# Preparing three FFN weights inside the last iterations of attention, in a gated cross-attention and quantised-FFN block

## What was changed

Only the four attention weights are loaded and turned in the preparation, each in a bank of its own, Wo first, so that the bias rows can be made right behind the second weight. The loads of the first batch's context and x are issued ahead of the weights. The three FFN weights are loaded into buffers of batches that are finished (parts of q_stack and k_stack), in iteration B + 1. Their quantisation (DVE), transposes (PE) and copies (ACT, DVE) are put in slots of iterations B + 1 to B + 3, through two PSUM banks. For w_gate and w_up each partition now scales by its own maximum; for w_down, which needs one for all partitions, the maxima are turned into a row and the largest is spread again, both by TensorE. GpSimd has no part in the weights any more.

```diff
--- before.py
+++ after.py
@@ -84,7 +84,7 @@
     eng.wait_ge(sems[batch.buf], batch.rnd * 16 + 16)
 
 
-def prepare(nc, dram, w, banks, keep):
+def prepare(nc, dram, x, ctx_in, w, banks, keep):
...
-        attn = ("Wq", "Wk", "Wv", "Wo")
-        ffn = ("w_gate", "w_up", "w_down")
+        attn = ("Wo", "Wk", "Wq", "Wv")
+        rows_x = x.rearrange("b (t p) d -> b p t d", p=P)
+        rows_c = ctx_in.rearrange("b (t p) d -> b p t d", p=P)
         nat = {n: sb(f"nat_{n}", [P, T * D]) for n in attn}
-        nat.update({n: sb(f"nat_{n}", [P, I * D // P]) for n in ffn})
...
+            sp.dma_start(keep["c_in"][:], rows_c[0]).then_inc(keep["c_loaded"], 16)
+            sp.dma_start(keep["x_in"][:], rows_x[0]).then_inc(keep["x_loaded"], 16)
+            for n in attn:
+                sp.dma_start(nat[n][:].rearrange("p (o i) -> p o i", o=T),
                              w[n].rearrange("(o p) i -> p o i", p=P)).then_inc(nat_in[n], 16)
-                if n == ffn[0]:
+                if n == attn[0]:
                     sp.dma_start(bo_row[:], w["bo"].rearrange("(a n) -> a n", a=1)).then_inc(bias_in, 16)
...
-            steps = 0
-            banks_used = len(attn)
-            for m, n in enumerate(ffn):
-                def step(ins):
-                    ins.then_inc(dve_step, 1)
-                dve.wait_ge(nat_in[n], 16)
-                blocks = nat[n][:].rearrange("p (k i) -> p k i", i=BLOCK)
-                spread = [P, nblk, BLOCK]
-
-                step(nc.vector.tensor_reduce(wabs[:], blocks, X, ALU.max, apply_absolute_value=True))
-                dve.wait_ge(dve_step, steps + 1)
-                step(nc.vector.tensor_scalar(wscale[:], wabs[:], 1.0 / WQMAX, EPS_Q, ALU.mult, ALU.max))
-                dve.wait_ge(dve_step, steps + 2)
-                step(nc.vector.reciprocal(winv[:], wscale[:]))
-                nc.vector.tensor_reduce(smax[:, 2 * m:2 * m + 1], wscale[:], X, ALU.max).then_inc(scales_max, 1)
-                dve.wait_ge(dve_step, steps + 3)
-
-                step(nc.vector.tensor_tensor(wround[:].rearrange("p (k i) -> p k i", i=BLOCK), blocks,
-                                             winv[:].unsqueeze(2).to_broadcast(spread), ALU.mult))
-
-                dve.wait_ge(scales_spread, m + 1)
-                largest = smax[:, 2 * m + 1:2 * m + 2]
-                step(nc.vector.tensor_scalar(keep["unscale"][:, m:m + 1], largest, 1.0 / WTOP, None, ALU.mult))
-                dve.wait_ge(dve_step, steps + 5)
-                step(nc.vector.reciprocal(smax[:, 2 * m:2 * m + 1], keep["unscale"][:, m:m + 1]))
-                dve.wait_ge(dve_step, steps + 6)
-                step(nc.vector.tensor_scalar(wscale[:], wscale[:], smax[:, 2 * m:2 * m + 1], None, ALU.mult))
-                dve.wait_ge(dve_step, steps + 7)
-                nc.vector.tensor_tensor(blocks, wround[:].rearrange("p (k i) -> p k i", i=BLOCK),
-                                        wscale[:].unsqueeze(2).to_broadcast(spread), ALU.mult)\
-                    .then_inc(weight_quantised, 1)
-                steps += 7
-                dve.wait_ge(weight_quantised, m + 1)
-                for k in range(banks_used, banks_used + nat[n].shape[1] // (4 * P)):
-
-                    dve.wait_ge(bank_copied, k + 1)
-                    _, _, _, dst, rows = plan[k][0]
-                    at = place(plan[k])
-                    nc.vector.tensor_tensor(dst[1][:, at:at + 4 * P], banks[k % 4][:], dst[0][:, at:at + 4 * P],
-                                            ALU.subtract).then_inc(low_parts, 1)
-                banks_used = k + 1
-            dve.wait_ge(low_parts, len(plan) - len(attn))
+            dve.wait_ge(ones_set, 7)
 
         @block.gpsimd
         def _(pool):
-            for m in range(len(ffn)):
-                pool.wait_ge(scales_max, m + 1)
-                nc.gpsimd.partition_all_reduce(smax[:, 2 * m + 1:2 * m + 2], smax[:, 2 * m:2 * m + 1], P, RMAX)\
-                    .then_inc(scales_spread, 1)
-                if m < 2:
-                    src, dst = ((brow, brest), (brest, brest2))[m]
-                    pool.wait_ge(part_step, 2 * m + 1)
-                    nc.gpsimd.tensor_tensor(dst[:], src[:], bpart[:, m, :], ALU.subtract).then_inc(part_step, 1)
+            for m, (src, dst) in enumerate(((brow, brest), (brest, brest2))):
+                pool.wait_ge(part_step, 2 * m + 1)
+                nc.gpsimd.tensor_tensor(dst[:], src[:], bpart[:, m, :], ALU.subtract).then_inc(part_step, 1)
 
...
+                if k == 1:
                     pe.wait_ge(bias_in, 112)
-                    pe.wait_ge(bank_copied, len(attn))
...
+                if k == 1:
                     act.wait_ge(out_bias_made, 1)
                     nc.scalar.activation(bpart[:, 0, :], banks[5][0:1, 0:D], ACT.Copy)
                     nc.scalar.activation(brow[:], banks[5][0:1, 0:D], ACT.Copy).then_inc(part_step, 1)
-                if k > len(attn) + 2 and k <= len(attn) + 4:
-                    m = k - len(attn) - 2
...
+        ffn = ("w_gate", "w_up", "w_down")
+        WCOLS, GROUPS = I * D // P, 3
+        nblk = WCOLS // BLOCK
+        nat = {n: t[:].rearrange("p h t -> p (h t)").bitcast(F32)[:, 0:WCOLS]
+               for n, t in zip(ffn, (q_stack[2], k_stack[2], q_stack[0]))}
+        wround = parts["q"][:].rearrange("p k t -> p (k t)").bitcast(I16)
+        wabs, wscale, winv = (sb(n, [P, nblk]) for n in ("wabs", "wscale", "winv"))
+        wmax, wpeak = sb("wmax", [P, 2 * len(ffn)]), sb("wpeak", [1, 1])
+        nat_in = {n: sem(f"in_{n}") for n in ffn}
+        weight_sized, weight_rounded, weight_scaled = sem("weight_sized"), sem("weight_rounded"), sem("weight_scaled")
+        weight_small, largest_row, largest_found = sem("weight_small"), sem("largest_row"), sem("largest_found")
+        largest_spread, weight_transposed = sem("largest_spread"), sem("weight_transposed")
+        weight_high, weight_low = sem("weight_high"), sem("weight_low")
+        SIZE_AT = {(B + 1, 3): 0, (B + 2, 0): 1, (B + 2, 6): 2}
+        ROUND_AT = {(B + 1, 5): 0, (B + 2, 2): 1, (B + 3, 0): 2}
+        SCALE_AT = {(B + 1, 7): 0, (B + 2, 4): 1, (B + 3, 2): 2}
+        TURN_AT = {(B + 2, 1): 0, (B + 2, 3): 1, (B + 2, 5): 2, (B + 2, 7): 3, (B + 3, 1): 4, (B + 3, 3): 5,
+                   (B + 3, 5): 6, (B + 3, 6): 7, (B + 3, 7): 8}
+
+        def blocks_of(group):
+
+            n = ffn[group // GROUPS]
+            rows, cols = w[n].shape[0] // P, w[n].shape[1] // P
+            blks = [(o, c) for c in range(cols) for o in range(rows)]
+            return n, rows * P, blks[group % GROUPS * 4:group % GROUPS * 4 + 4]
+
+        def weight_bank(group):
+
+            return scoreT_bank[group % 2]
+
+        def place(group):
+
+            n, rows, blks = blocks_of(group)
+            at = blks[0][1] * rows + blks[0][0] * P
+            return [keep[n + "T"][k][:, at:at + 4 * P] for k in range(2)]
+
...
             def load_x(b):
-                if not b.real:
+                if not b.real or b.n == 0:
...
+            def load_weights():
+
+                for n, last in zip(ffn, (B - 3, B - 3, B - 2)):
+                    sp.wait_ge(scoredT, (last + 1) * 2 * PAIRS)
+                    sp.dma_start(nat[n].rearrange("p (o i) -> p o i", o=w[n].shape[0] // P),
+                                 w[n].rearrange("(o p) i -> p o i", p=P)).then_inc(nat_in[n], 16)
+
             def steps(rnd, unit):
+                if rnd * NBUF + unit == B + 1:
+                    load_weights()
                 load_x(Batch(rnd, unit, -1))
...
+            def weight_top(group):
+
+                act.wait_ge(weight_transposed, group + 1)
+                nc.scalar.activation(place(group)[0], weight_bank(group)[:], ACT.Copy).then_inc(weight_high, 1)
...
+                    if (rnd * NBUF + unit, slot) in TURN_AT:
+                        weight_top(TURN_AT[(rnd * NBUF + unit, slot)])
...
+            def size_weight(m):
+
+                n = ffn[m]
+                dve.wait_ge(nat_in[n], 16)
+                if m:
+                    dve.wait_ge(weight_scaled, m)
+                nc.vector.tensor_reduce(wabs[:], nat[n].rearrange("p (k i) -> p k i", i=BLOCK), X, ALU.max,
+                                        apply_absolute_value=True).then_inc(weight_small, 1)
+                dve.wait_ge(weight_small, 5 * m + 1)
+                nc.vector.tensor_scalar(wscale[:], wabs[:], 1.0 / WQMAX, EPS_Q, ALU.mult, ALU.max).then_inc(weight_small, 1)
+                dve.wait_ge(weight_small, 5 * m + 2)
+                nc.vector.tensor_reduce(wmax[:, m:m + 1], wscale[:], X, ALU.max).then_inc(weight_sized, 1)
+                nc.vector.reciprocal(winv[:], wscale[:]).then_inc(weight_small, 1)
+
+            def round_weight(m):
+
+                n = ffn[m]
+                spread = [P, nblk, BLOCK]
+                if m == 0:
+                    dve.wait_ge(parts_stored["q"], 16 * B)
+                if n == "w_down":
```

(135 more changed lines are left out.)

## What the kernel has to compute

```python
# x, ctx: (32, 256, 256) f32;  Wq, Wk, Wv, Wo: 256x256;  w_gate, w_up: 768x256;  w_down: 256x768
x = x + tanh(g_xattn[0]) * xattn(layernorm(x), ctx, ctx, Wq, bq, Wk, bk, Wv, bv, Wo, bo)
x = x + tanh(g_ffn[0])   * ffn(layernorm(x), w_gate, w_up, w_down)

def xattn(...):   # 16 heads of 16, rotary q and k, |i - j| <= 50 window, softmax, output projection
    ...
def ffn(x, w_gate, w_up, w_down):
    x = act_qdq(x)                          # 16 bits, one scale: max over the whole tensor
    up   = act_qdq(x @ lpbq_dequant(w_up).T)
    gate = act_qdq(x @ lpbq_dequant(w_gate).T)
    gate = act_qdq(gate * fixed_qdq_u16(sigmoid(gate)))
    return act_qdq(gate * up) @ lpbq_dequant(w_down).T

def lpbq_dequant(w):                        # 4 bits, one scale for each 32 neighbours of a row
    wb = w.reshape(O, I // 32, 32)
    s = max(max(abs(wb), -1) / 7, 1e-12)
    return (clip(round(wb / s), -8, 7) * s).reshape(O, I)
```

## The kernel as it stood

| what | before |
|---|---|
| time, median of 3 runs (lowest to highest) | 1405.16 us (1403.41 to 1405.55) |
| profiled execution: its time, span | 1403.11 us, 1401.4 us |
| preparation, until attention's first load is issued | 48.16 us |
| attention, from there to FFN's first instruction on VectorE | 48.16 to 843.03 us |
| PE busy over the span | 1209.1 us (86%) |
| DVE busy over the span | 1214.9 us (87%) |
| DVE busy in 0 to 48, 48 to 60, 820 to 830, 830 to 843 us | 26.22, 6.01, 2.18, 2.41 us |
| granted PE clock in 0 to 48, 820 to 830, 830 to 843 us | 0.65, 0.84, 0.63 |
| one FFN weight on DVE: block maxima, scales and reciprocals, rounding, product | 1.75, about 1.3, 1.76, 1.76 us |
| one 128x512 block of it: ACT copy, DVE remainder | 0.60, 0.69 us |

### Profiler output for the unedited kernel

How to read it: one execution, slowest core, us unless ns; L and a number is a source line. 1 busy time by engine, 2 the same in 40 slices (tenths; PEclk the granted TensorE clock), 3 DMA queues, 4 the chain that set the end, 5 groups by cost and what they waited for, 6 DMA issues and landing times. The chain is left out here.

```text
span 1401.4 us, 27833 instructions
## 1 busy us (share of the span) xinstructions
PE 1209.1 (86%) x8960; PEld 796.4 (57%) x8992; DVE 1214.9 (87%) x3602; ACT 832.9 (59%) x1336; POOL 562.6 (40%) x1360
## 2 busy tenths in 40 slices
PE   3367989898989898998989858999899979977998
PEld 2245666666666666666767643444333334436887
DVE  4678998998998999999999836998899989997986
ACT  2225665666675666667565545664677779983332
POOL 1127777776777777778777640000000000000000
PEclk7679999999999999999999988999999999998999
DMA  3175767666666667675756311222455455556764
GB/s 113 30 166 124 165 140 156 141 156 147 149 149 147 151 146 160 147 160 142 179 128 156 89 35 56 101 103 100 157 186 189 165 180 198 187 177 203 235 237 165
DMA packets 132369, 207.27 MB, mean 148 GB/s; under 512 B 11159, under 2 KB 97050, under 8 KB 126106
## 3 DMA queue, kind: packets, MB, share of 16 engines
q1 hardware_dynamic: 132250, 205.86, 54.0%
HBM read 125.60 MB, written 79.69 MB: 146 GB/s over the span
## 5 line engine op out<-in xcount | busy, mean ns | idle before, releaser
L586 ACT ACTIVATE probs<-psum 128x356 f32<-128x356 f32 x512 | 210.2, 464 | 235.2 <-PE psum L851 235.0
L697 DVE CUSTOM_DVE_ANT_0 psum<-psum,band 128x178 f32<-128x178 f32 x1024 | 318.2, 372 | 18.5 <-PE psum L834 13.0
L519 POOL TENSOR_SCALAR_AFFINE_SELECT probs<-probs 128x154 f32<-128x154 f32 (+1 forms) x512 | 222.9, 444 | 168.0 <-ACT probs L586 163.3
L1013 PE MATMUL psum<-xnT,w_upT 128*128 (+1 forms) x1152 | 260.9, 384 | 19.1 <-DVE maxima L1237 8.8
L1013 PEld LDWEIGHTS psum<-xnT,w_upT 128*128 128x128 f16 x1152 | 109.8, 99 | 170.1 <-issue 32.4
L834 PE MATMUL psum<-k_stack,q_stack 96*128 96x178 bf16 x1024 | 145.7, 246 | 56.2 <-DVE smax L697 50.9
L528 POOL TENSOR_SCALAR_AFFINE_SELECT probs<-probs 128x254 f32<-128x254 f32 (+1 forms) x512 | 189.7, 394 | 0.0
L851 PE MATMUL psum<-q_stack,k_stack 98*128 98x178 bf16 x1024 | 129.5, 242 | 16.1 <-DMA q_stack<-shiftT 9.2
L834 PEld LDWEIGHTS psum<-k_stack,q_stack 96*128 96x128 bf16 x1024 | 75.1, 99 | 119.0 <-DVE smax L697 101.9
L697 DVE DVE_READ_ACCUMULATOR2_ANT smax<- 128x1 f32 x1024 | 142.6, 139 | 0.0
L1613 PE MATMUL psum<-w_downT,xnT 128*128 128x256 f16 x1152 | 128.1, 275 | 16.0 <-DVE xnT L1563 16.0
(11 more groups left out here) (189 smaller groups left out, 2271.1 us busy)
## 6 DMA issues: line engine op xcount, KB each, us to landing
k_parts_scratch<-k_parts SPq DMA_DIRECT2D x32, 384.0 KB, 2.6
q_parts_scratch<-q_parts SPq DMA_DIRECT2D x32, 384.0 KB, 2.6
k_stack<-k_parts_scratch SPq DMA_DIRECT2D x32, 384.0 KB, 5.1
q_stack<-q_parts_scratch SPq DMA_DIRECT2D x32, 384.0 KB, 7.4
gate_scratch<-g_stage SPq DMA_DIRECT2D x16, 768.0 KB, 3.3
g_in<-gate_scratch SPq DMA_DIRECT2D x16, 768.0 KB, 4.6
sig_scratch<-w_gateT SPq DMA_DIRECT2D x32, 384.0 KB, 2.3
sig_again<-sig_scratch SPq DMA_DIRECT2D x32, 384.0 KB, 3.4
```

The lines of the kernel that those rows point to most:

```text
L519: nc.gpsimd.affine_select(out=t[:, :, 0:n], in_=t[:, :, 0:n], pattern=[[0, 2], [1, n]], compare_op=ALU.is_ge, fill=0.0, base=WINDOW - off, ...
L586: nc.scalar.activation(ring_tile(probs, b, pair, c)[:].rearrange("p e j -> p (e j)"), scoreT_bank[c][:, 0:2 * SPAN], ACT.Exp, scale=DK ** ...
L697: ins = nc.vector.tensor_tensor_reduce(out=mine, in0=mine, in1=keep["band"][:, t, :], scale=1.0, scalar=-3e38, op0=ALU.add, op1=ALU.max, a ...
L1013: last = nc.tensor.matmul(bank[:], weights[wp][:, c * I + f * P:c * I + (f + 1) * P], x_parts[:, c, bass.ds(j * (2 * TILE) + xp * TILE, TI ...
```

## Measured

New time over old: 0.9841, so faster.

The kernel after takes 1382.65 us (median of 3 runs, 1381.28 to 1383.38) against 1405.16 us (1403.41 to 1405.55): 22.5 us less, a ratio of 0.9841 with a 95% interval of 0.9819 to 0.9864.

The account below looks back on a forecast made before the run. Where the change acts, chains of short steps, not an engine, were taken to bound the kernel. 1405.2 us less 29.5 at the start plus 9 for the tail gave 1384.7, predicted as 1385 us, range 1377 to 1394.

Parts of the forecast that it names:

- 29.5 us won at the start: Preparation and first slots: attention begins at about 23.5 us, taking off 24.5; first moments 4 us sooner, x another 1.
- 9 us lost at the end of attention: Drain of attention: last maximum 10 to 12 us later relative to attention's start, 2 to 3 of them free.
- GpSimd's changes of kind: Preparation: bias rows wait for GpSimd, whose operations of two kinds stand 6 to 8 us apart with nothing to wait for.
- the chain before the six bias DMAs: Preparation: weights' loads to about 9 us, bias product to 12.5, GpSimd and ACT in turn to 17.
- the landing of the six DMAs: End of preparation: six DMAs take 3.79 us and then land, so that attention begins at about 23.5 us.
- The early load of x: First slots of attention: x is already there, which saves another 1 us.
- The last maximum: End of attention: attention's last maximum comes 10 to 12 us later relative to the start of attention.
- The order of VectorE's program: Last batches: waits in program order hurt, about 3 us at the divisions and about 3 us more at the last residual.
- The division of the last batch: Last batch on DVE: its divisions come behind scaling w_up, about 3 us late.
- The last residual: End of attention on DVE: stands behind a remainder whose transposes follow the output projection, about 3 us more.
- 2 to 3 us of the later end cost nothing: End of attention: before, the stage's end waited for GpSimd, whose last operation took 2.2 us after the last maximum.
- The way to the other side: Last batch: hand-offs for nine groups each stall its chain 3 to 4 us, 32 in all, about 1408 us; slower 0.03.

## Review

### Why the prediction was right, and which terms were off

Forecast were 1385 us, as 29.5 us won at the start less 9 us lost at the end of attention. Measured were 1382.65 us: 32.45 us won until the first batch's x is normalised, and 11.1 us lost between the residual of batch 29 (the addition of attention's output to x; the batches are 0 to 31) and the FFN's first instruction. In between the lead grew by 1.3 us and in the FFN it shrank by 0.8, neither of which was forecast, so the spans differ by 21.8 us. Two sizes were off in opposite directions, 3 us at the start and 2 us at the end, and partly cancelled: that the sum came within 2.4 us owes something to luck.

- **The main cause is the shorter start of the kernel.** It has two parts, and one run parts them. With GpSimd's maxima alone taken out of the kernel before, the time fell from 1403.8 to 1391.56 us, 12.2 us, and the first x was ready 12.4 us earlier. The other 20.1 us of the start are the three weights' own load, quantisation and transposes, which no longer stand ahead of attention, together with the new order of the loads and bias rows, which no run tested by itself. 11.1 us of these are paid again at the end, so the move itself is worth about 9 us, and the larger part of the gain isn't the move.
- **That GpSimd's changes of kind were on the chain was forecast and is shown.** Between a subtraction and a maximum it stood idle for 5.9, 6.8 and 5.8 us with nothing to wait for (the forecast read 6 to 8), and took the first moments 4.0 us late. One maximum of 0.38 us, put back between the two subtractions of the new kernel, moved all that follows by 13.0 us and the time to 1394.44 us.
- **The start was undersized by 3 us.** The forecast let attention begin at 23.5 us; it began at 20.85. Of these 2.65 us, 1.55 are the chain before the six bias DMAs, which ended at 15.45 us instead of 17: the forecast had taken over 2.25 us for the first subtraction, which took 0.66 us here, and also in the kernel before once its maxima were taken out. The rest is the landing of the six DMAs, forecast at 2.7 us and measured at 1.5 (issued until 19.32 us).
- **The early load of x was forecast at 1 us and is worth 0.15 us.** With both loads put back to attention the wait of 1.04 us for x came back, but the preparation ended 1.05 us earlier, as the attention weights landed earlier.
- **The end of attention cost more than forecast, and the term that the sum gave no cost is the loads of the weights.** The last maximum was forecast 10 to 12 us later, counted from attention's start. Counted so it came 7.2 us later, but that has in it the 5 us that the first slots got shorter, which the forecast counted apart. Counted from the first normalised x, behind those slots, it came 12.4 us later, and counted from the residual of batch 29, 13.65 us. The last batch's shift rows, DMAs of 4 KB, were issued behind 2.3 MB of weights and TensorE waited 2.95 us; the projection after that ran at a granted clock of 0.55, near the 1.2 GHz level, for 3.41 instead of 1.89 us at 2.4 GHz. With the loads moved to either side of these rows the wait was gone and this stretch was 15.71 instead of 20.19 us (before: 15.70). The slow projection was not gone: it was now the next one, 3.62 us, as in the kernel before. So the distance from batch 29 to the FFN fell only from 52.1 to 49.0 us, and the loads are worth 3.1 us.
- **The order of VectorE's program cost about what was said.** The division of the last batch that stands behind the scaling of w_up started 12.35 us after the residual of batch 30 (8.41 before), 3.9 us late where 3 were forecast. Only part of it is that scaling: the first division of that batch was already 3.0 us late (5.45 against 2.43), behind w_up's block maxima and a remainder of w_gate, and the scaling held the second for 1.3 us after its input was there. The last residual waited for the remainder of a group and a maximum, 2.4 us behind the end of its projection at 805.23 us (forecast: 3). These lines of the timeline after show both, the second with VectorE busy without a gap until the residual:

```profile
798.42 1.11 PE L964 MATMUL psum<-ident,outT 128*128 128x128 f32 x4 [1.18 <-ACT outT L524]
...
799.18 1.76 DVE L728 TENSOR_TENSOR k_stack<-q_parts,wscale 128x1536 f32<-128x1536 int16 x1
...
800.85 0.25 DVE L758 RECIPROCAL rden<-psum 128x16 f32<-128x16 f32 x1
...
806.44 0.69 DVE L736 TENSOR_TENSOR w_upT<-psum,w_upT 128x512 f16<-128x512 f32 x1 [1.73 <-ACT w_upT L571]
807.04 0.68 DVE L822 TENSOR_REDUCE xmax<-xnT 128x1 f32<-128x512 f32 x1
807.64 0.74 DVE L775 SCALAR_TENSOR_TENSOR x<-psum,tanh,x 128x512 f32<-128x512 f32 x1
```

- **That 2 to 3 us of the later end cost nothing was right.** Before, the stage waited for GpSimd's last operation, and the last maximum ended 3.08 us ahead of the FFN's first instruction; after, 0.53 us. That takes 2.55 us off the 13.65 and leaves the 11.1.
- **The way to the other side didn't come.** It had the hand-offs of the nine groups stall the last batch's chain by 32 us in all; with everything counted, the end of attention got 11.1 us longer.
- **What stays open.** Without the 3.1 us of the loads, 8.0 us of the loss are left (49.0 us against 41.0 before, each with one projection at the lower clock). They are the weights' work, since with all of it left out the distance was 39.5 us, with no projection at the lower clock. How they divide between hand-offs and quantisation isn't settled: with the transposes, copies and remainders left out the distance was 52.4 us, but then the quantisation ran beside GpSimd's last cuts and both projections had the lower clock. Two pieces are seen in the rows after the last residual: GpSimd's first operation is 1.6 us longer beside the rounding of w_down, and the last maximum, whose input was ready at 816.81 us, starts 2.4 us later, behind the remainders of w_down's groups:

```profile
816.21 0.60 ACT L605 ACTIVATE xnT<-psum 128x512 f32<-128x512 f32 x1 [0.26 <-PE psum L836]
...
818.58 0.69 DVE L736 TENSOR_TENSOR w_downT<-psum,w_downT 128x512 f16<-128x512 f32 x1 [0.19 <-ACT w_downT L571]
819.19 0.68 DVE L822 TENSOR_REDUCE xmax<-xnT 128x1 f32<-128x512 f32 x1
```

### What to carry to other kernels

Work that is moved from a preparation into the drain of a pipeline is not free there: price the chain of the last batches, its small DMAs behind the new large ones included, and issue large loads on either side of a small one that the chain needs, which was worth 3.1 us here. Before moving work, look at what its engine waits for: here an idle of about 6 us ahead of most GpSimd operations of another kind was more than half of the gain, and taking out the three maxima alone brought 12.2 of the 22.5 us (one of them, that of w_down, needs another way to be made, as the new kernel has it on TensorE). When two early loads are put ahead of others on one queue, count what they push back.

### What the runs showed of the hardware

- After a change between `PARTITION_ALL_REDUCE` and `TENSOR_TENSOR` on GpSimd, in either direction, there were 5.5 to 7.6 us of idle in the runs here where the input was there early. Where it came late less was seen: before, the first moments were taken 4.0 us late, after 15.12 us of idle, and the first subtraction started 0.6 us after its input and took 2.25 instead of 0.66 us. `AFFINE_SELECT` and `TENSOR_TENSOR` alternate all through attention without such a gap.
- GpSimd is held up by some operations of VectorE. Its first operation on the last batch's moments took 0.19 us in the kernel before and 1.80 us after, beside VectorE's rounding of w_down, 1.6 us on the chain of the last batch:

```profile
809.09 0.30 DVE L635 BATCH_NORM_AGGREGATE moments<-stats 128x2 f32<-128x6 f32 x2
...
809.47 1.80 POOL L462 TENSOR_TENSOR ln_small<-moments,lnconst 128x2 f32<-128x2 f32 x1 [14.81 <-DVE moments L635]
809.47 1.74 DVE L707 TENSOR_TENSOR q_parts<-q_stack,winv 128x1536 int16<-128x1536 f32 x1
```

  The Trainium skill, GPSIMD Engine Reference, section Key points, states that GpSimd shares its SBUF interfaces with VectorE and contends with VectorE instructions that have two SBUF inputs. The rows agree: the slowed operation lies beside such a one, with two inputs in SBUF, and lasts about as long as it does (1.80 and 1.74 us).
- The eight matmuls of the output projection take 1.89 us at a granted clock of 1.00 and 3.4 to 3.6 us at 0.50 to 0.55. In the drain the clock fell once behind a wait of 2.95 us in which TensorE did almost nothing, but taking that wait away only moved the slow group to the next batch. Of the last two projections the last was slow before and with the loads apart, the first after, both with the transposes left out and neither with the weights left out: 1.5 to 1.7 us for each, though the code of the projection is the same in all.
